# Result turns and last rows of a graph-attention and expert kernel, pipelined over pairs of node blocks

## The chip, the cores and the metric

The kernel runs on one core of a Trainium2 chip. The metric is device time in microseconds (us), the median of the runs shown. The engines are named as in the profile: PE is TensorE (PEld its weight loads), DVE is VectorE, ACT is ScalarE, POOL is GpSimd, SP is SyncE. A q behind an engine's name is its instruction queue: SPq DMA_DIRECT2D is SyncE issuing a transfer, and its duration is the time that the issue held the queue, not the time of the transfer.

## What is computed

6250 nodes with 256 features, 100,000 edges sorted by destination. After a layer norm, three transformer convolutions with 8 heads of 32 run one after another (the second and third share their weights); their result is added to x. A layer norm and a mixture of 8 experts with top-1 routing and a capacity follow, again added.

```
def transformer_conv(x, src, dst, edge_attr, p, heads, d):
    q, k, v = x @ Wq + bq, x @ Wk + bk, x @ Wv + bv          # n x heads x d
    e = edge_attr @ We
    alpha = sum(q[dst] * (k[src] + e)) / sqrt(d)
    w = softmax of alpha over the edges of one dst
    out = segment_sum(w * (v[src] + e), dst)
    xr = x @ Wskip + bskip
    beta = sigmoid(concat(out, xr, out - xr) @ Wbeta)
    return beta * xr + (1 - beta) * out
x = x + conv(conv(conv(layernorm(x))))
x = x + experts(layernorm(x))      # argmax of the gate, position by cumsum, w1, relu, w2, times the probability
```

## The kernel before

The nodes are padded to 50 blocks of 128, handled as 25 pairs (`PAIRS`), in 5 rounds (`LOOPS`) of 5 pairs (`EU`). The program is a sequence of stages, and each engine runs its own written-out order of them, joined by semaphores:

- **Setup** (0 to 103 us of the profiled execution). Edge lists are loaded by indirect DMAs of GpSimd. SyncE sends small tables through DRAM: the block tables go out (L637), come back shifted (L641, L644), VectorE makes the boundary tables from them (from L1219), and these go out (L650). Only when they have landed does SyncE go on to the first turn. The table of expert slots, `slots_dram` (8192 rows of 514 floats), must be zero before rows are scattered into it: GpSimd issues eight zero fills for that, of some 2 MB each, right after its indirect loads (L809), in front of turn 0, and at the end of turn 0 a fill of one word per row with "no row here" (L814), 8192 words of 4 bytes.
- **Turn 0**: a layer norm of every pair, transposes, and the products with the weights of layer 0. SyncE loads the weights (`turn`, L657 on) and the rows (`rows_of`, L670).
- **Edge stage**, once per layer: gathers of k and v rows by GpSimd (L798), scores, softmax and sums on the other engines, results in `acc`. Its last instruction is ScalarE's copy at L933, which counts `acc_done`.
- **Result turn**, after the edge stages of layers 0 and 1. Per pair, VectorE's `epilogue` (L1299 to L1316) divides by the denominators, adds the edge term, forms z as a row sum with `wA` (product L1307, TENSOR_REDUCE L1308, bias L1309), waits for ScalarE's Exp (`mixing`, L832), mixes with the skip rows `xr`, and writes `hin`. TensorE transposes `hin` (L987) into `psG` and `psT`, ScalarE copies that to `hT` (L843), TensorE multiplies with the weights (L996, sixteen 128x512 products and eight narrow ones per pair), and VectorE takes the products out one pair later (`take`, L1344 to L1347) for GpSimd to store (L777, L778). `make_weights` (L1330 to L1334, five VectorE instructions over the new weights) stands behind the first pair's epilogue and gates the first transposes.
- **Last rows**, after the third edge stage: the same epilogue and in addition the residual, a layer norm (bn_stats, bn_aggr, a Sqrt on ScalarE, the scaling on VectorE), transposes, gate logits, and every fifth pair the routing of ten blocks (`route_1`, `route_2`, from L1535 and L1548), after which GpSimd scatters ten blocks of rows into `slots_dram` (L504). New and old pairs are already interleaved in its `slot(p)`. Exp and Sqrt alternate on ScalarE for each pair, with a table load (ACT_TABLE_LOAD) at each change.
- **Experts** (from about 4760 us), which the change leaves alone.

`edges` on VectorE ends with a wait for `acc_done`, then the wait for the epilogue's vectors (`e_in`) and the sum `wA` (L1506). SyncE waits for `acc_done` too before it loads these vectors (L673, L675), the new weights (L657, L658), the next vectors (L660, L662) and the first rows (L670).

## Time and profile before

| | us |
|---|---|
| median of 3 runs | 5227.49 (5226.73 to 5229.02) |
| profiled execution | 5236.58 |
| its span | 5234.9 |
| busy: PE, DVE, POOL, ACT | 4436.7, 4184.0, 2827.9, 2518.0 |

The tables of stretches ("windows") give for each stretch its length, then for each engine busy time and number of instructions, then the granted TensorE clock, the busy share of the DMA engines and the GB/s that they moved. Rows of the timeline give the start, the time (of a merged row from the first start to the last end), the engine, the line, the operation, what it writes and reads, its shape and number, and in brackets the idle time in front of it with what ended it. The page's list of DMA issues gives the queue, the number, the KB of each and the median time to landing.

### The profile page before, as it was taken

To read this page: it belongs to the slowest core of one execution; us is meant where nothing else is said; L and a number is where in the kernel's file an instruction comes from. 1 tells how busy PE (TensorE), PEld (TensorE's weight loads), DVE (VectorE), ACT (ScalarE), POOL (GpSimd) and SP (SyncE) were. 2 spreads that over 40 slices of the span, in tenths; PEclk is the share of its full clock that TensorE was granted. 3 is DMA by queue.
4 is the path that set the end of the run, shared out by engine and by line. 5 is a ranking of instruction groups with operands and counts; after the bars stand their busy time and mean duration, and the time that the engine had idled before them with its cause. 6 is when DMAs were issued, how large, how long until landed. Compare 5 with 4: busy or idle time off the path is not lost.

```text
span 5234.9 us, 107059 instructions
## 1 busy us (share of the span) xinstructions
PE 4436.7 (85%) x20495; PEld 3178.9 (61%) x20496; DVE 4184.0 (80%) x9994; ACT 2518.0 (48%) x6986; POOL 2827.9 (54%) x2941
## 2 busy tenths in 40 slices
PE   1978999999988889999999878899999999336998
PEld 0446667776764467677777644677677776224676
DVE  2549999999978789999999888799999998683344
ACT  0116666666640156666666501566666665332221
POOL 1127777777741277777777511777777776012111
PEclk9989999999999999999999999999999999557999
DMA  7458888888863388888888643888888887333221
GB/s 170 143 144 255 256 253 254 250 256 254 258 192 131 138 256 253 251 254 254 257 254 253 199 141 129 253 253 256 253 252 251 252 257 224 98 109 117 93 79 43
DMA packets 564105, 1079.08 MB, mean 206 GB/s; under 512 B 115447, under 2 KB 355891, under 8 KB 564016
## 3 DMA queue, kind: packets, MB, share of 16 engines
q0 software_dynamic: 246160, 805.26, 49.4%
q1 hardware_dynamic: 317856, 272.91, 17.7%
q14 instruction: 67, 0.55, 0.0%
q8 instruction: 22, 0.36, 0.0%
HBM read 957.81 MB, written 124.42 MB: 207 GB/s over the span
## 4 chain that ended last, share of the span: by engine, by line
issue 23%; PE 22%; DVE 22%; POOL 22%; DMA 7%; DVEq 2%; ACT 1%; SPq 1%; POOLq 0%; ACTq 0%
POOL s_ring L798 21%; PE psQ L996 5%; DVE s_W L1469 5%; DMA s_ring<-kv_dram,s_idxb 4%; PE psQ L572 4%; PE psA L1080 4%; PE psQ L1024 2%; PE psT L586 2%; PE psA L586 2%; DVE s_prod L1389 1%; DVE s_ring L1344 1%; DVE s_ring L1345 1%; DMA s_W<-meta_dram 1%; DVE s_prod L1395 1%; DVE s_M L1446 1%
## 5 line engine op out<-in xcount | busy, mean ns | idle before, releaser
L798 POOL DMA_INDIRECT s_ring<-kv_dram,s_idxb x2640 | 2568.9, 973 | 933.8 <-issue 841.7
L1080 PE MATMUL psA<-s_W,s_G 128*128 128x272 f32 x5280 | 1420.6, 409 | 118.7 <-DVE psA L1482 112.2
L1024 PE MATMUL psQ<-s_qring,s_OH 128*128 128x264 f32 x5280 | 1422.6, 402 | 85.1 <-DVE s_prod L1395 47.2
L1024 PEld LDWEIGHTS psQ<-s_qring,s_OH 128*128 128x128 f32 x5280 | 938.9, 193 | 297.0 <-issue 102.0
L1080 PEld LDWEIGHTS psA<-s_W,s_G 128*128 128x128 f32 x5280 | 905.3, 191 | 351.8 <-issue 161.0
L1389 DVE TENSOR_TENSOR s_prod<-psQ,s_ring 128x1024 f32<-128x1024 f32 x660 | 804.8, 1219 | 270.0 <-DMA s_ring<-kv_dram,s_idxb 118.9
L1469 DVE TENSOR_TENSOR s_W<-s_ring,s_PP 128x256 f32<-128x256 f32 x2640 | 947.1, 421 | 33.8 <-PE psA L1080 11.9
L855 ACT ACTIVATE s_G<-s_iota_r,s_ndl 128x128 f32<-128x128 f32 x2640 | 864.5, 391 | 10.7 <-PE psA L1004 10.7
L1404 DVE TENSOR_REDUCE s_alpha<-s_prod 128x32 f32<-128x1056 f32 x660 | 827.0, 1253 | 23.6
L908 ACT ACTIVATE s_acc<-psA x1320 | 518.0, 392 | 554.2 <-PE psA L1067 533.7
L870 ACT ACTIVATE s_OH<-psG 128x512 f32<-128x512 f32 x660 | 394.6, 598 | 620.5 <-PE psG L1013 620.5
L996 PE MATMUL psQ<-s_ring,s_OH 128*128 128x512 f32 x1200 | 557.1, 607 | 36.1 <-ACT s_OH L843 34.8
L777 POOL DMA_DIRECT2D kv_dram<-s_ring x75 | 53.2, 709 | 714.3 <-DVEq L1351 714.3
L1013 PE MATMUL psG<-s_ident,s_G 128*128 128x128 f32 x2640 | 415.9, 280 | 25.8 <-ACT s_G L863 8.9
L863 ACT ACTIVATE s_G<-s_G 128x512 f32<-128x512 f32 x660 | 413.2, 626 | 15.8
L996 PEld LDWEIGHTS psQ<-s_ring,s_OH 128*128 128x128 f32 x1200 | 218.0, 192 | 271.4 <-issue 218.1
L1013 PEld LDWEIGHTS psG<-s_ident,s_G 128*128 128x128 f32 x2640 | 302.0, 141 | 89.9 <-issue 43.0
L515 POOL DMA_INDIRECT out<-s_ring x64 | 67.5, 1055 | 397.9 <-DVE s_ring L618 330.8
L1067 PE MATMUL psA<-s_noughts 128*128 128x1 bf16 x1320 | 222.4, 169 | 0.0
L605 DVE TENSOR_TENSOR s_W<-psA,s_acc 128x256 f32<-128x256 f32 x32 | 13.6, 425 | 261.1 <-PE psA L586 260.3
L572 PE MATMUL psQ<-s_ring,s_G 128*128 128x466 f32 (+1 forms) x512 | 213.1, 577 | 0.8 <-ACT s_ring L529 0.8
L504 POOL DMA_INDIRECT slots_dram<-s_ring,s_prod x50 | 57.4, 1148 | 270.3 <-DVEq L1570 256.5
(252 smaller groups left out, 4275.4 us busy)
## 6 DMA issues: line engine op xcount, KB each, us to landing
s_qring<-qx_dram SPq DMA_DIRECT2D x1320, 132.0 KB
s_ring<-kv_dram,s_idxb POOLq DMA_INDIRECT x2640, 3.7
qx_dram<-s_ring POOLq DMA_DIRECT2D x75, 521.0 KB, 4.4
kv_dram<-s_ring POOLq DMA_DIRECT2D x75, 512.0 KB, 3.2
s_G<-qx_dram SPq DMA_DIRECT2D x75, 257.0 KB, 2.8
s_ring<-slots_dram SPq DMA_DIRECT2D x8, 2056.0 KB, 8.8
s_res<-res_dram SPq DMA_DIRECT2D x165, 64.5 KB
slots_dram<-s_zt POOLq DMA_DIRECT2D x4, 2064.0 KB, 28.2
```

What stands on the lines that cost most here:

```text
L572: last = pe.matmul(psQ[:, q % 4, 0:n], w1[:, r, c, f * P:(f + 1) * P], xsT[:, c, at:at + n], start=(c == 0), stop=(c == 1))
L798: pool.indirect_dma_start(kv[:, an.r, t, :], None, kv_dram, bass.IndirectOffsetOnAxis(ap=idxb[:, an.r, t:t + 1], axis=0)).then_inc(kv_in[a ...
L855: act.activation(G[:, x.r, x.i * J + j, :], iota_r[:, :], ACT.Abs, bias=ndlV[:, ds(x.t + j, 1)]).then_inc(s["g_abs"], 1)
L863: act.activation(flat, flat, ACT.Relu, bias=1.0, scale=-1.0).then_inc(s["g_ready"], 1)
L908: act.activation(here, psA2[:, ds(other, 1), 0:HEADS * AW].rearrange("p b w -> p (b w)"), ACT.Copy).then_inc(s["retired"], 1)
L996: last = pe.matmul(sums, hT[:, n, c, :], weights(c), start=(c == 0), stop=(c == 1))
L1013: last = pe.transpose(psG[:, j * P:(j + 1) * P], G[:, x.r, x.i * J + j, :], ident[:, :])
L1024: last = pe.matmul(psQ[:, j, 0:QW], OH[:, j, :], qring[:, 2 * x.i + h, :], start=True, stop=True)
L1080: last = pe.matmul(here, G[:, q.r, q.i * J + j, :], W[:, q.half, j, :, :].rearrange("p h w -> p (h w)"), start=False, stop=True, skip_grou ...
L1389: dve.tensor_tensor(prod[:, :, :, 0:HD], split(psQ[:, :, 0:D]), split(kv[:, x.r, x.tiles, 0:D]), ALU.mult).then_inc(s["k_used"], 1)
L1404: dve.tensor_reduce(alpha[:, x.r, x.i * J * HEADS:(x.i + 1) * J * HEADS] .rearrange("p (j h) -> p j h", j=J), prod[:, :, :, :], AX, ALU.ad ...
L1469: last = dve.tensor_tensor(W[:, x.half, j, :, 0:HD], kv[:, x.r, x.i * J + j, D:2 * D].rearrange("p (h d) -> p h d", h=HEADS), PP[:, x.r, x ...
```

## The change

Five parts.

1. **Fills.** The zero fills leave GpSimd's queue and the setup. There are now eight fills of two transfers each, of 1 MB, half of them issued by ScalarE at the start of the first result turn and half at the start of the second. The one-word fill is issued by ScalarE at the start of the last rows.
2. **Vectors ahead.** SyncE loads the epilogue's vectors and the next turn's vectors when the edge stage's last q product is out, not after `acc_done`; VectorE forms `wA` before it waits for `acc_done`.
3. **Result turn over three pairs.** VectorE's slot works on the sums of pair p, the mixing of pair p-1 and the products of pair p-2. ScalarE takes over the row sum (two Copy instructions with an accumulated output and the bias inside Exp) and the product (1-beta)*out; the subtraction xr-out goes. ScalarE's order per pair is: scaled sums of the old pair, copies of its transposed rows, then the row sums of the new pair.
4. **Last rows** the same way; one Sqrt serves two pairs, and the normalised rows are written by ScalarE, two pairs at a time. TensorE's logits alternate between two places in PSUM.
5. The routing follows the pairs' later logits (`routed`, `counted`), over `PAIRS + 4` slots.

```diff
@@ POOL @@
-            pool.wait_ge(s["zt_ready"], 1)
-            FR_ = SLOT_ROWS // FILLS
-            for i in range(FILLS):
-                for at, n in ((0, D), (D, D + 2)):
-                    pool.dma_start(by_part[:, i * FR_:(i + 1) * FR_, at:at + n],
-                                   zt[:, 0:n].unsqueeze(1).to_broadcast([P, FR_, n])).then_inc(s["zero_st"], 16)
             turn(0)
-            pool.wait_ge(s["zero_st"], FILLS * 32)
-            pool.wait_ge(s["nowhere_set"], 1)
-            pool.dma_start(by_part[:, :, AT_TOK:AT_TOK + 1],
...
@@ names @@
-        FILLS = 4
+        FILLS = 8
+        FILL = SLOT_ROWS // FILLS
+        def rooted(p):
+            return 2 <= p < PAIRS and p % 2 == 0 or p == PAIRS
+        def normed(p):
+            if p == PAIRS + 1:
+                return [PAIRS - 1]
+            return [p - 3, p - 2] if p % 2 == 1 and 3 <= p <= PAIRS else []
+        shown = [min(p for p in range(PAIRS + 4) if (m + 1) * EU - 1 in normed(p)) for m in range(LOOPS)]
+        routed = {p + 1: m for m, p in enumerate(shown)}
@@ SP @@
-                sp.wait_ge(s["acc_done"], l + 1)
+                sp.wait_ge(s["q_ready"], (l + 1) * STEPS + SB)
                 held(sp)
+            next_vectors(0)
             turn(0)
...
                 epilogue_weights(l)
+                next_vectors(l + 1)
+                sp.wait_ge(s["acc_done"], l + 1)
+                held(sp)
                 turn(l + 1)
@@ ACT @@
+            def z_of(it, r, rows_in):
                 act.wait_ge(s["z_ready"], it + 1)
-                act.activation(ez[:, :], zc[:, :], ACT.Exp, scale=-1.0).then_inc(s["z_exp"], 1)
+                for n in range(2):
+                    act.activation(tw[:, n, :], tw[:, n, :], ACT.Copy, accum_out=zr[:, n:n + 1]).then_inc(s["z_sum"], 1)
+                act.wait_ge(s["z_sum"], it * 2 + 2)
+                act.wait_ge(xr_in[r], rows_in)
+                for n in range(2):
+                    last = act.activation(ez[:, n:n + 1], zr[:, n:n + 1], ACT.Exp, bias=xr[:, r, n, 0:1], scale=-1.0)
+                last.then_inc(s["z_exp"], 1)
+            def scaled_sums(it, own):
+                act.wait_ge(s["beta_ready"], it + 1)
+                for n in range(2):
+                    last = act.activation(t2[:, n, :], own[:, n, :], ACT.Identity, scale=omb[:, n:n + 1])
+                last.then_inc(s["u_done"], 1)
+            def result_turn(l):
+                for i in range(FILLS // 2):
+                    at_row = (l * (FILLS // 2) + i) * FILL
+                    for at, n in ((0, D), (D, D + 2)):
+                        act.dma_start(by_part[:, ds(at_row, FILL), at:at + n],
+                                      zt[:, 0:n].unsqueeze(1).to_broadcast([P, FILL, n])).then_inc(s["zero_st"], 16)
...
+                def round_(m, first):
+                    for r in range(EU):
+                        if r:
+                            scaled_sums(l * PAIRS + m * EU + r - 1, ov_of[r - 1])
+                            old_turned(m, r - 1)
...
+                        z_of(l * PAIRS + m * EU + r, r, ((l + 1) * LOOPS + m + 1) * 16)
@@ ACT, last rows @@
+            act.wait_ge(s["zero_st"], FILLS * 32)
+            act.dma_start(by_part[:, :, AT_TOK:AT_TOK + 1],
+                          nowhere[:, :].bitcast(F32).unsqueeze(1).to_broadcast([P, SLOT_ROWS, 1]),
...
+            for p in range(PAIRS + 4):
                 q = p - 1
                 if 0 <= q < PAIRS:
-                    deviations(PAIRS + q)
+                    scaled_sums((LAYERS - 1) * PAIRS + q, ovs[q % 2])
+                for g in normed(p):
+                    act.wait_ge(s["ln_ready"], g // 2 + 1)
...
+                        last = act.activation(y[:, n, :], x2[:, n, :], ACT.Identity, bias=nmr[:, g % 2, n:n + 1],
+                                              scale=rstd2[:, g % 2, n:n + 1])
+                    last.then_inc(s["h_ready"], 1)
                 if p < PAIRS:
-                    mixing((LAYERS - 1) * PAIRS + p)
+                    z_of((LAYERS - 1) * PAIRS + p, p % EU, (LAYERS * LOOPS + p // EU + 1) * 16)
+                for g in normed(p):
+                    for n in range(2):
+                        turned((LAYERS * PAIRS + g) * 2 + n, n)
...
+                if rooted(p):
+                    act.wait_ge(s["ln_var"], PAIRS + (p + 1) // 2)
+                    act.activation(sd2[:, :, :], ve2[:, :, :], ACT.Sqrt).then_inc(s["ln_sd"], 1)
@@ DVE, result turn @@
+                def slot(m, r):
...
+                    if new:
+                        ea.inc(dve.tensor_scalar(den[:, :, :], two[:, :, :, HD], 1e-16, None, ALU.add))
+                        ea.inc(dve.reciprocal(rden[:, :, :], den[:, :, :]))
+                        ea.inc(dve.tensor_tensor(tew[:, :, :], two[:, :, :, HD + 1], rden[:, :, :], ALU.mult))
+                        ea.inc(dve.tensor_tensor(split(ova), two[:, :, :, 0:HD], bc(rden[:, :, :]), ALU.mult))
+                        dve.wait_ge(s["z_sum"], p * 2)
+                        ea.inc(dve.tensor_tensor(split(tw), split(over(we_bc)), bc(tew[:, :, :]), ALU.mult))
+                    if old:
+                        dve.wait_ge(s["z_exp"], q + 1)
+                        eb.inc(dve.tensor_scalar(zb[:, :], ez[:, :], 1.0, None, ALU.add))
+                        eb.inc(dve.reciprocal(beta[:, :], zb[:, :]))
+                        dve.tensor_tensor(omb[:, :], ez[:, :], beta[:, :], ALU.mult).then_inc(s["beta_ready"], 1)
+                    if out_:
+                        take(l + 1, mt, rt_, 0)
+                    if old:
+                        dve.wait_ge(s["u_done"], q + 1)
+                        dve.wait_ge(s["tr_done"], (q + PAIRS) * 2 + 2)
+                        for n in range(2):
+                            last = dve.scalar_tensor_tensor(hin[:, rq, n, :], xr[:, rq, n, 1:], beta[:, n:n + 1],
+                                                            t2[:, n, :], ALU.mult, ALU.add)
+                        last.then_inc(s["h_ready"], 1)
+                    if new:
+                        ea.inc(dve.tensor_tensor(ova, ova, tw, ALU.add))
+                        dve.tensor_tensor(tw, ova, over(wA), ALU.mult).then_inc(s["z_ready"], 1)
+                    if out_:
+                        take(l + 1, mt, rt_, 1)
+                        taken(l + 1, mt, rt_)
```

VectorE's slot of the last rows has the same order, with these in it: the logits of two pairs in the slots behind a `normed` one, one reciprocal and one product `nmr` for two pairs in a `normed` slot, then the mixing, the residual, bn_stats, bn_aggr and the variance of pair p-1, and at the end `route_2` and `route_1` where `routed` says so.

## Rows read from the trace of the kernel before

**Rows 1.** Windows: length, busy of PE, PEld, DVE, ACT, POOL, clock, DMA.
```profile
33.00:82.00 49.00, 4.93 (x24) 4.25 (x24) 5.46 (x24) 0.00 (x0) 7.19 (x6) 1.00 1.02 265
...
131.00:352.00 221.00, 211.43 (x698) 108.92 (x696) 116.95 (x337) 26.47 (x78) 34.03 (x48) 1.00 0.41 138
...
1580.30:1813.00 232.70, 214.53 (x701) 111.14 (x702) 204.66 (x484) 21.45 (x74) 34.14 (x48) 0.99 0.38 131
...
4471.50:4730.00 258.50, 72.90 (x293) 61.05 (x294) 204.18 (x724) 88.36 (x145) 47.56 (x40) 0.50 0.35 109
```

**Rows 2.** Timeline of the setup and the start of turn 0.
```profile
23.69 1.31 SPq L637 DMA_DIRECT2D meta_dram<-s_W  x3
...
31.73 8.46 POOL L809 DMA_DIRECT2D slots_dram<-s_zt  x7
33.48 14.95 SPq L641 DMA_DIRECT2D s_W<-meta_dram  x4
...
79.52 0.17 DVE L1219 TENSOR_TENSOR s_W<-s_W 110x8 f32<-110x8 f32 x1 [42.38 <-DMA s_W<-meta_dram]
...
81.63 16.66 SPq L650 DMA_DIRECT2D tab_dram<-s_W  x5
...
101.83 1.15 POOL L809 DMA_DIRECT2D slots_dram<-s_zt  x1 [61.64 <-issue]
102.54 0.86 SPq L657 DMA_DIRECT2D s_ring<-in_wcat  x2
...
122.73 0.75 DVE L1275 BATCH_NORM_STATS2 s_stats<-s_G 128x6 f32<-128x256 f32 x2 [34.08 <-DMA s_G<-in_x]
```

**Rows 3.** Timeline, last product taken in a turn and first scores after it.
```profile
351.80 0.16 DVE L1347 TENSOR_TENSOR s_ring<-psA,s_wx 128x9 f32<-128x9 f32 x1
...
381.25 1.23 DVE L1389 TENSOR_TENSOR s_prod<-psQ,s_ring 128x1024 f32<-128x1024 f32 x1 [28.74 <-DMA s_ring<-kv_dram,s_idxb]
...
1812.53 0.16 DVE L1347 TENSOR_TENSOR s_ring<-psA,s_wx 128x9 f32<-128x9 f32 x1
...
1830.12 1.23 DVE L1389 TENSOR_TENSOR s_prod<-psQ,s_ring 128x1024 f32<-128x1024 f32 x1 [13.95 <-DMA s_ring<-kv_dram,s_idxb]
```

**Rows 4.** Timeline, head of the first result turn.
```profile
1558.56 0.40 ACT L933 ACTIVATE s_acc<-psA 128x272 f32<-128x272 f32 x1 [0.41 <-PE psA L1080]
...
1560.83 0.86 SPq L657 DMA_DIRECT2D s_ring<-in_wcat  x2
...
1571.97 0.69 DVE L1307 TENSOR_TENSOR s_W<-s_W,s_wA 128x512 f32<-128x512 f32 x1 [4.06 <-DMA s_G<-qx_dram]
...
1580.33 0.68 PE L987 MATMUL psG<-s_ident,s_ring 128*128 128x128 f32 x2 [21.81 <-DVE s_wx L1334]
```

**Rows 5.** Timeline, VectorE's row sum in a result turn.
```profile
1789.94 0.69 DVE L1308 TENSOR_REDUCE s_zr<-s_W 128x2 f32<-128x512 f32 x1
```

**Rows 6.** Page's list of DMA issues: the zero fills and the one-word fill.
```profile
slots_dram<-s_zt POOLq DMA_DIRECT2D x4, 2064.0 KB, 28.2
slots_dram<-s_nowhere POOLq DMA_DIRECT2D x1, 32.0 KB, 20.2
```

**Rows 7.** Timeline, SyncE's issues held while expert weights load.
```profile
4742.17 0.73 SPq L469 DMA_DIRECT2D s_ring<-in_w  x1
...
4742.94 3.07 SPq L471 DMA_DIRECT2D s_acc<-in_b  x1
```

**Rows 8.** Timeline, one slot of the last rows: table load, Exp, VectorE's wait.
```profile
4485.31 1.28 ACT L832 ACT_TABLE_LOAD   x1
...
4486.60 0.20 ACT L832 ACTIVATE s_ez<-s_zc 128x2 f32<-128x2 f32 x1
...
4486.84 0.17 DVE L1588 TENSOR_SCALAR s_zb<-s_ez 128x2 f32<-128x2 f32 x1 [3.06 <-ACT s_ez L832]
```

**Rows 9.** Timeline: `route_2` and the ten scatters behind it, first and last.
```profile
4600.50 0.23 DVE L1548 TENSOR_REDUCE s_prod<-s_prod 128x10 f32<-128x80 f32 x1
...
4605.22 0.99 POOL L504 DMA_INDIRECT slots_dram<-s_ring,s_prod  x1 [40.59 <-DVEq L1570]
...
4618.11 2.29 POOL L504 DMA_INDIRECT slots_dram<-s_ring,s_prod  x1 [0.30 <-issue]
```

More of the change, by code:

```diff
@@ L1358, in round_ @@
                         if r > 0:
-                            take(m, r - 1, first)
+                            stored(0, m, r - 1, first)
+                            for n in range(2):
+                                take(0, m, r - 1, n)
+                            taken(0, m, r - 1)
                         elif not first:
-                            take(m - 1, EU - 1, isinstance(m, int) and m == 1)
+                            stored(0, m - 1, EU - 1, isinstance(m, int) and m == 1)
+                            for n in range(2):
+                                take(0, m - 1, EU - 1, n)
@@ L1663, in _ @@
             dve.wait_ge(s["gate_in"], 3 * 16)
-            for p in range(PAIRS + 2):
+            for p in range(PAIRS + 4):
                 slot(p)
-            route_2(LOOPS - 1)
             moe_dve(dve)
```

324 lines of the change are left out of this document (175 added, 149 removed).

## The prediction, made before the changed kernel was run

> **What bounds the kernel now.** I read the page first, for the stages, and then the windows of the stages that the change touches, because its busy shares are means over stages with different limits. The three edge stages (the first from 381 to 1559 us [rows 3, 4]) and the experts are not touched; what can move is the setup, the start and end of turn 0, the two result turns and the last rows.
>
> In the setup no engine is the bound. From 33 to 82 us the DMA engines are full (share 1.02, 265 GB/s) and no engine is busy for more than 8 us of the 49 [rows 1]. The timeline says what with and who suffers: GpSimd issues seven zero fills from 31.73 us on, and SyncE's four reads of a 3 KB table, issued from 33.48 us, hold its queue for 14.95 us and end VectorE's wait only at 79.52 us; five small table writes then hold it for 16.66 us; SyncE reaches the weights of turn 0 at 102.54 us, when the eighth fill has just been issued, and the first rows arrive at 122.73 us [rows 2].
>
> Turn 0 shows what TensorE's side of a turn needs: 221.0 us for 25 pairs, 211.4 of them TensorE's, so 8.84 us for a pair. The result turn does the same products at the same clock (0.99) and takes 232.7 us, 9.31 for a pair, with VectorE busy for 204.7 us and TensorE for 214.5 [rows 1]. So VectorE's epilogue holds it, but TensorE is only 0.47 us per pair behind: this is the reader's main figure, for it caps what a shorter epilogue can bring. In the last rows TensorE is idle (72.9 of 258.5 us); VectorE has 204.2, and in a plain slot it waits 3.06 us for Exp, which stands on ScalarE behind a Sqrt, the copies and a table load [rows 1, 8].
>
> **1. Fills out of the setup.** The meta writes are issued by 25.0 us and the reads behind them start at 33.48 [rows 2]: 2640 elements of 4 bytes in 8.5 us with no fill beside them, 3.2 ns each and a fixed part in it. Four reads of 440 elements are then some 5.7 us plus 2 for latency, 7.7 us (estimated from that row): VectorE starts at 41.2 in place of 79.5, 38.3 us less. The five writes (2200 elements) need 7 us plus 2 of issue, 9 in place of 20.9 (81.63 to 102.54), 11.9 less. Sum 50.2. Its ends: 20 if the small elements are what is slow (only part of the reads' wait goes), 57 if they cost only latency. I take 50, since the row nearest to it is the unburdened write. Next, from the weights' issue to the first rows: 20.2 us now (102.54 to 122.73), and 11.1 in the result turn, where no fill runs (1560.83 to 1571.97) [rows 2, 4]: 9.1 less.
>
> The page of the Trainium skill "DMA: Bandwidth & Descriptors", section "Queues, rings and completion order", says that each DMA engine serves the queues that have work in turn, a packet at a time. By that rule, which the held small reads agree with, nothing is freed for good: the same megabytes will stand beside whatever loads run where they are now issued.
>
> **2. One-word fill out of turn 0's end.** From the last take to the first scores it is 29.3 us after turn 0 (351.96 to 381.25) and 17.4 after the first result turn (1812.69 to 1830.12) [rows 3]; the difference, 11.9 us, is what 8192 four-byte writes with a landing of 20.2 us [rows 6] cost in front of the first gathers. It goes. Ends 8 and 12.
>
> **3. Result turns, steady part.** VectorE loses the reduce (0.69 [rows 5]), the subtraction and the small bias addition, gains one small product: 9.31 falls to about 8.0. ScalarE gains two row sums, two Exp and two scalings of 256 columns, some 2.5 us of a pair in which it is busy for 0.9 (21.45 over 25 [rows 1]). Copies first on ScalarE means that TensorE finds `hT` as early as in turn 0. So TensorE's 8.84 is next: at most 0.47 times 25, 11.7 us; I take 10 in each turn, for the first pairs fill the pipeline. Ends 0 (the new cross-engine loop is no shorter) and 11.7.
>
> **4. Result turns, head.** Now it is 21.4 us from `acc_done` (1558.96) to the first transposes (1580.33) [rows 4]. VectorE starts some 6 us earlier, but the weights still load only after `acc_done`, so without fills I would expect 18. The fills are what decides. ScalarE issues 8 transfers, 8192 elements of 1 KB, before its first row sum. SyncE's queue shows that an issue is held when enough is outstanding: with some 2,800 elements issued within 5 us, a load of 4 KB is held for 3.07 us, where the megabyte ahead of it took 0.73 [rows 7]. So ScalarE can hand off some 2,000 elements and must wait while 6.3 MB drain, with about 2 MB of SyncE's loads between them, at the 265 GB/s of rows 1: 31 us. Behind that: row sums 0.7, a table load 1.28 [rows 8], two Exp 0.45, VectorE's three small steps 0.7, scalings 0.8, mixing 0.9: transposes at +36, 14.6 later than now. Meanwhile VectorE and TensorE have nothing to do; nothing covers it. Ends: +18 (never held, transfers invisible) and +67 (GpSimd's last fill was held 61.64 us [rows 2]). Per turn +14.6 - 10 = +4.6, twice +9.2.
>
> **5. Vectors ahead.** Hidden in both result turns by the weights; nothing taken. If its cover went it would be worth those 6 us.
>
> **6. Last rows.** A plain slot now is about 10.5 us with 3.06 of waiting, so 7.5 of work [rows 8]. The reduce, the subtraction, the two scalings and the bias go (1.9), two small products come (0.3), and steps that were interleaved with another pair's now follow on their own results (some nine times 0.12): 7.2. In every second slot VectorE waits for the logits of two pairs, whose copies and products run one behind the other on ScalarE and TensorE, about 2.2 us: 8.3 on average. Routing adds 3.9 (4600.50 to about 4604.4 [rows 9]) plus 1.8 (seven linked steps of some 0.26) in five slots, 1.15 a slot, of which the waits hide 0.3: 9.15. Now it is 258.5 / 25 = 10.34 [rows 1]. So 24 slots give 28.6 us. Against it: `route_2` of rounds 0 and 2 comes two slots later (slots 9 and 19 in place of 7 and 17), and the wait for its ten scatters (4605.22 to 4620.40 and a landing, 19 us [rows 9]) in slots 11 and 21 comes after about 13.8 us: 5.5 each, 11. Two more slots in the drain: 2.3. And the one-word fill: if ScalarE's queue is held in proportion (6,100 of 8,192 elements of 20.2 us [rows 6], 15 us), the first Exp comes 7 us later than now. Sum -28.6 + 11 + 2.3 + 7 = -8.3; ends -35 and +15.
>
> On the table loads that one root for two pairs saves: the row shows a load of 1.28 us and Exp 0.01 us behind it [rows 8]. The Trainium skill ("ScalarE: Activation LUTs", "What ACT_TABLE_LOAD costs") gives a switch as 1.28 us and a drain of about 1.38. By the page the 25 or so loads saved would free 66 us of ScalarE, by the row 32; the row decides, and since VectorE sets the slot in my sum neither changes it.
>
> **The sum.** -50.2 - 9.1 - 11.9 + 9.2 - 8.3 = -70.3 us against the profiled execution's 5236.6, so 5166.3; that execution is 9.1 above the median of the runs, which gives 5157. The case's own range is 5135 to 5180.
>
> **Rivals.**
> *ScalarE is not held.* An issue returns in about half a microsecond whatever is outstanding. For: SyncE's two weight loads do (0.86 for both [rows 2]); against: rows 7. Then only the shared DMA engines count: the weights' 1.9 MB at half of 265 GB/s take 15 us, `make_weights` 5, the next pair's slot 5, transposes at +25, 11 less per turn than in my sum, and the last rows lose their 7: 5157 - 29 = 5128.
> *The small transfers are slow by themselves.* For: their elements are 8 bytes, and at 82 us most fills had drained, yet the writes still took 20.9 us. Against: the 8.5 us for 2640 elements. The setup gives 20 in place of 50: 5187.
> *The turns keep their period.* The loop VectorE, ScalarE, VectorE, TensorE is longer in steps; if a row sum on ScalarE stands in front of a copy in each pair, 9.31 stays: 5157 + 20 = 5177.
> *Slower.* ScalarE stands in its queue at the head of both result turns for as long as the fills last, and these crawl beside SyncE's loads. With a hold H the total is 5157 + 2 (H - 31). It passes the time before from H = 66 us; GpSimd took 70 us to issue its eight (31.73 to 101.83 [rows 2]), but for twice the bytes. At H = 80 it is 5255. It decides only if 8.4 MB run below about 125 GB/s.
>
> **Chances.** The forecast 0.50, not held 0.22, small transfers slow 0.11, period kept 0.10, slower 0.04, rest (mixes of these) 0.03. Eight in ten: 5110 to 5188. A difference of 0.2%, some 10 us, is about what a measurement of this kernel can tell from none. Faster 0.95, same 0.01, slower 0.04.
>
> **What would show it.** Setup: the weights of turn 0 issued near 52 us, not 103. Turn 0's end: some 17 us to the first scores. Result turn: the eight issues on ScalarE's queue, together near 30 us, and the first transposes near +36; then 8.9 us from pair to pair. Last rows: a long issue of the one-word fill, waits of VectorE for DMA in slots 11 and 21, slots of 7 and 9 us in turn. It would be wrong if the issues are short, or if the small tables still take 60 us.

## The result, and where the time went

The changed kernel takes 5135.9 us (median of four runs, 5135.5 to 5140.4), the kernel before on the same chip 5228.3 (5226.7 to 5229.7): ratio 0.9828, 95% interval 0.9817 to 0.984. The forecast was 5157 with a range of 5110 to 5188: the sign and the range hold, and the change brings 21 us more than I wrote. The total alone would not decide between the theories: it lies closer to the rival "not held" (5128) than to the forecast. The rows below do.

I cut both traces at the same events and subtracted. `acc_done` is the end of an edge stage, "first gather" GpSimd's first of the next stage, `den` VectorE's first step of a slot.

| stretch | before | after | difference | forecast |
|---|---|---|---|---|
| start to first transposes of turn 0 | 130.2 | 67.8 | -62.4 | -59.3 |
| turn 0, to the last product taken | 221.6 | 221.5 | -0.1 | 0 |
| from there to the first gather | 16.7 | 9.1 | -7.6 | -11.9 |
| edge stages, three | 3570.7 | 3570.5 | -0.2 | 0 |
| heads of the result turns, two | 42.5 | 62.3 | +19.8 | +29.2 |
| rest of the result turns, two | 465.0 | 444.0 | -21.0 | -20 |
| turns' ends to the first gathers, two | 18.2 | 18.1 | -0.1 | 0 |
| `acc_done` to the first `den` of the last rows | 6.9 | 11.1 | +4.2 | +7 |
| first `den` to the last | 247.4 | 217.3 | -30.1 | -17.6 |
| from there to the end | 515.8 | 512.4 | -3.4 | +2.3 |
| span | 5234.9 | 5134.1 | -100.8 | -70.3 |

(The forecast's own entry for the last rows is their four terms -28.6, +11, +2.3 and +7.) The profiled execution of before was 8 us above its median and that of after on its median; a second profile of before, below, has a setup 8.4 us shorter.

The page's windows of after, for the stages of [rows 1] (first the window, its length, then busy PE, PEld, DVE, ACT, POOL, the granted clock, DMA share and GB/s):

```profile
67.80:289.30 221.50, 212.07 (x700) 109.63 (x700) 117.83 (x341) 26.48 (x78) 34.17 (x48) 1.00 0.41 137
1488.60:1519.80 31.20, 0.00 (x0) 0.00 (x0) 10.82 (x23) 2.69 (x9) 0.00 (x0) 0.54 1.03 318
1519.80:1742.30 222.50, 213.11 (x700) 109.93 (x700) 171.90 (x432) 68.82 (x242) 34.52 (x48) 0.99 0.42 145
4404.40:4625.00 220.60, 68.49 (x280) 57.78 (x280) 175.92 (x610) 121.21 (x317) 34.38 (x32) 0.50 0.42 121
```

The result turn is now as long as turn 0 (222.5 and 221.5): VectorE has fallen from 204.66 to 171.90 and TensorE is the bound. The second line is the turn's head: 31 us in which TensorE does nothing and the DMA engines are full.

Setup, the answer to [rows 2]: SyncE's queue, then VectorE. The reads of the small table are held for 2.67 us in place of 14.95, the table writes for 2.42 in place of 16.66, and the turn's weights go out at 50.99 in place of 102.54.

```profile
32.85 2.67 SPq L665 DMA_DIRECT2D s_W<-meta_dram  x4
...
39.48 2.42 SPq L674 DMA_DIRECT2D tab_dram<-s_W  x5
49.62 0.38 SPq L679 DMA_DIRECT2D s_qring<-in_we  x1
...
50.99 0.91 SPq L687 DMA_DIRECT2D s_ring<-in_wcat  x2
...
37.37 0.17 DVE L1299 TENSOR_TENSOR s_W<-s_W 110x8 f32<-110x8 f32 x1 [1.34 <-DMA s_W<-meta_dram]
...
60.31 0.75 DVE L1355 BATCH_NORM_STATS2 s_stats<-s_G 128x6 f32<-128x256 f32 x2 [13.81 <-DMA s_G<-in_x]
```

Head of the first result turn, the answer to [rows 4]: ScalarE with its queue, then VectorE, then TensorE.

```profile
1488.61 0.40 ACT L999 ACTIVATE s_acc<-psA 128x272 f32<-128x272 f32 x1 [0.40 <-PE psA L1160]
1488.77 26.35 ACTq L877 DMA_DIRECT2D slots_dram<-s_zt  x8
1515.53 0.42 ACT L853 ACTIVATE s_W<-s_W 128x256 f32<-128x256 f32 x1 [26.52 <-issue]
...
1499.23 0.42 DVE L1382 TENSOR_TENSOR s_wB<-s_qring 128x256 f32<-128x256 f32 x1 [6.64 <-DMA s_ring<-in_bcat]
...
1516.56 0.69 DVE L1459 TENSOR_TENSOR s_W<-s_qring,s_tew 128x512 f32<-128x512 f32 x1 [11.63 <-ACT s_W L853]
...
1519.83 0.69 PE L1067 MATMUL psG<-s_ident,s_ring 128*128 128x128 f32 x2 [31.26 <-DVE s_ring L1476]
```

ScalarE has nothing to wait for (`<-issue`) and yet does not reach its row sum for 26.5 us: it stands in its own eight issues. VectorE waits 11.63 us for that row sum, and TensorE 31.26 us for VectorE. The first two issues return at once, and from the third on each is held (durations in ns, the first two issues, then the third):

```profile
L877 ACTq DMA_DIRECT2D slots_dram<-s_zt x2: 445/448/450, 1488.8 to 1489.4; - x2
...
L877 ACTq DMA_DIRECT2D slots_dram<-s_zt x1: 4088/4088/4088, 1490.0 to 1490.0; - x1
```

Turn 0's end, the answer to [rows 3]: the last product taken and the first scores.

```profile
289.26 0.16 DVE L1395 TENSOR_TENSOR s_ring<-psA,s_wx 128x9 f32<-128x9 f32 x1
...
306.89 1.23 DVE L1520 TENSOR_TENSOR s_prod<-psQ,s_ring 128x1024 f32<-128x1024 f32 x1 [16.92 <-DMA s_ring<-kv_dram,s_idxb]
```

Last rows: VectorE's waits from 4390 to 4640 us (in total, times, longest).

```profile
DVE s_qring L1698 <- PE psQ L1226: 17.2, 24, 2.2
DVE s_W L1752 <- DMA slots_dram<-s_ring,s_prod: 16.8, 2, 8.6
DVE s_den L1713 <- DMA s_qring<-in_gate_b: 10.2, 1, 10.2
```

And the timeline at the first of the two stalls, in slot 11 as forecast; the other, of 8.24 us, is in slot 21.

```profile
4504.39 0.88 DVE L1752 SCALAR_TENSOR_TENSOR s_W<-s_G,s_beta,s_W 128x256 f32<-128x256 f32 x2 [8.58 <-DMA slots_dram<-s_ring,s_prod]
```

Exp, which cost VectorE 3.06 us in a plain slot [rows 8], is all but gone. In the kernel before, between 4464 and 4720 us, it was the first line of that list, and no wait for a scatter stood in it:

```profile
DVE s_zb L1588 <- ACT s_ez L832: 47.4, 19, 3.1
```

What is left is the wait for logits, two long stalls for scatters, and one wait for the gate's loads at the start.

### The profile page after: what moved, and what is told of

Same layout as the page of the kernel before. It is cut to its first block, busy times and chain, and to the rows that moved or that the text cites. A ratio compares the mean times of both kernels' runs of the same rounds, so it can differ in the third digit from the quotient of the medians.

```text
span 5134.1 us, 107446 instructions
## 1 busy us (share of the span) xinstructions
PE 4439.8 (86%) x20495; PEld 3179.4 (62%) x20496; DVE 4095.6 (80%) x9797; ACT 2655.9 (52%) x7523; POOL 2812.5 (55%) x2932
## 4 chain that ended last, share of the span: by engine, by line
PE 30%; issue 24%; POOL 18%; DVE 17%; DMA 6%; DVEq 2%; ACT 1%; ACTq 1%; POOLq 0%; SPq 0%
POOL s_ring L828 18%; PE psQ L1076 11%; DVE s_W L1600 6%; PE psA L1160 5%; DMA s_ring<-kv_dram,s_idxb 4%; PE psQ L596 4%; PE psQ L1104 3%; PE psA L610 2%; PE psT L610 2%; DVE s_prod L1520 1%; PE psA L1076 1%; ACTq L877 1%; DVE s_prod L1526 1%; DVE s_M L1577 1%; DVE s_F L1575 1%
## 5 line engine op out<-in xcount | busy, mean ns | idle before, releaser
L1600 DVE TENSOR_TENSOR s_W<-s_ring,s_PP 128x256 f32<-128x256 f32 x2640 | 947.3, 421 | 33.9 <-PE psA L1160 11.9
L921 ACT ACTIVATE s_G<-s_iota_r,s_ndl 128x128 f32<-128x128 f32 x2640 | 866.3, 391 | 10.5 <-PE psA L1084 10.4
L1076 PEld LDWEIGHTS psQ<-s_ring,s_OH 128*128 128x128 f32 x1200 | 217.9, 192 | 260.5 <-issue 217.8
L1392 DVE TENSOR_TENSOR s_ring<-psQ,s_ring 128x512 f32<-128x512 f32 x150 | 103.8, 692 | 155.4 <-PE psA L1076 155.1
## 6 DMA issues: line engine op xcount, KB each, us to landing
kv_dram<-s_ring POOLq DMA_DIRECT2D x75, 512.0 KB, 3.2
```

Source lines behind the costliest of these rows:

```text
L921: act.activation(G[:, x.r, x.i * J + j, :], iota_r[:, :], ACT.Abs, bias=ndlV[:, ds(x.t + j, 1)]).then_inc(s["g_abs"], 1)
L1076: last = pe.matmul(sums, hT[:, n, c, :], weights(c), start=(c == 0), stop=(c == 1))
L1600: last = dve.tensor_tensor(W[:, x.half, j, :, 0:HD], kv[:, x.r, x.i * J + j, D:2 * D].rearrange("p (h d) -> p h d", h=HEADS), PP[:, x.r, x ...
```

## The experiments

All are variants of the changed kernel but the last. Their stretches, cut as above ("head": `acc_done` to the first transposes; "rest": from there to the last product; all in us):

| kernel | start | to gather | head 1 | rest 1 | head 2 | rest 2 | to `den` | slots | end | median |
|---|---|---|---|---|---|---|---|---|---|---|
| changed | 67.8 | 9.1 | 31.2 | 222.5 | 31.1 | 221.5 | 11.1 | 217.3 | 512.4 | 5135.9 |
| fills_back | 127.8 | 14.9 | 16.2 | 221.5 | 17.2 | 221.5 | 4.3 | 217.8 | 512.0 | 5169.0 |
| fills_pool | 68.9 | 9.2 | 18.9 | 221.5 | 18.3 | 222.8 | 11.3 | 219.2 | 510.2 | 5114.9 |
| fills_spread | 68.2 | 9.2 | 17.5 | 222.3 | 16.2 | 221.5 | 12.6 | 218.4 | 510.3 | 5109.8 |
| spread_merged | 69.0 | 9.3 | 16.9 | 222.9 | 16.4 | 222.9 | 4.4 | 217.9 | 512.1 | 5098.6 |
| merged_gate | 70.0 | 9.4 | 16.9 | 222.9 | 16.3 | 222.0 | 0.9 | 217.8 | 512.1 | 5099.6 |
| vectors_back | 67.7 | 9.4 | 34.7 | 222.2 | 35.3 | 222.3 | 16.3 | 217.4 | 510.2 | 5153.4 |
| sums_first | 69.2 | 9.2 | 31.5 | 238.9 | 32.3 | 238.2 | 11.6 | 218.1 | 512.5 | 5174.4 |
| more_roots | 69.0 | 9.2 | 32.0 | 222.6 | 31.8 | 222.3 | 12.8 | 222.1 | 513.1 | 5146.1 |
| more_work | 67.2 | 8.5 | 31.3 | 223.0 | 31.9 | 222.7 | 10.5 | 222.8 | 511.8 | 5141.8 |
| half_scatters | 67.3 | 9.4 | 31.6 | 222.2 | 31.4 | 222.2 | 11.4 | 206.0 | 504.4 | 5117.8 |
| before, again | 121.8 | 15.2 | 20.8 | 232.6 | 20.6 | 232.9 | 6.2 | 247.4 | 515.9 | 5225.8 |

A single edge stage takes from 1185.0 to 1195.5 us over these traces, and the sum of the three from 3563.9 to 3575.1, without order. So a difference of some 6 us between two of the totals says nothing, and I read each experiment in its own stretches. The kernel before, run beside the variants, took 5231.2 us with the first four, 5234.3 with merged_gate, vectors_back, sums_first and more_roots, and 5226.8 with the others, so medians of different groups differ by a few us for that reason too.

**The fills where they were** (fills_back)

```diff
@@ POOL @@
+            FR_ = SLOT_ROWS // 4
+            for i in range(4):
+                for at, n in ((0, D), (D, D + 2)):
+                    pool.dma_start(by_part[:, i * FR_:(i + 1) * FR_, at:at + n],
...
             turn(0)
+            pool.dma_start(by_part[:, :, AT_TOK:AT_TOK + 1],
...
@@ ACT, result_turn and last rows @@
-                        act.dma_start(by_part[:, ds(at_row, FILL), at:at + n],
...
-            act.dma_start(by_part[:, :, AT_TOK:AT_TOK + 1],
```

> The changed kernel with its fills where they were before: GpSimd issues the eight zero fills in the setup and the one-word fill at the end of turn 0; ScalarE issues none. Everything else is the change. Theory (the heads of the result turns are late because of the fills): setup +62.4 and first gathers +7.5 us come back; each result turn's first transposes come at about +18 us after acc_done in place of +30.8, 12.8 less, twice 25.6; the last rows' first Exp some 4.5 us earlier. Sum +39.8 on 5135.9, about 5176. Rival (the heads are late because the new loop of VectorE and ScalarE is long, whatever the fills): the heads stay at +30 and the time is about 5201.

Measured: 5169.0 us (5158.7 to 5171.2), ratio to before 0.9872 (0.9856 to 0.9889). The setup is 60.0 us longer and the first gather 5.8, the heads are 15.0 and 13.9 shorter, the `den` of the last rows 6.8 earlier. The theory stands: the heads are late because of the fills, and moving them is worth 60.0 + 5.8 - 28.9 - 6.8 = 30.1 us net; by the medians it is 33, and 30 when each kernel is taken against the kernel before of its own group. What is left of the change without them is 5231.2 - 5169.0 = 62 us, from the turns and the last rows.

**The same fills from another queue** (fills_pool): the same eight transfers behind `acc_done`, issued by GpSimd.

```diff
@@ POOL @@
+            def fills(l):
+                pool.wait_ge(s["acc_done"], l + 1)
+                for i in range(FILLS // 2):
...
+                        pool.dma_start(by_part[:, ds(at_row, FILL), at:at + n],
...
                 edges(l)
+                fills(l)
                 turn(l + 1)
@@ ACT, result_turn @@
-                        act.dma_start(by_part[:, ds(at_row, FILL), at:at + n],
```

> The zero fills at the same place in the result turns (behind acc_done), but issued by GpSimd, so that ScalarE isn't held. Theory of the held queue: ScalarE's first row sum runs as soon as VectorE has it and the first transposes come near +20 to +24 in place of +30.8, 7 to 11 us less per turn, 5114 to 5122 in all. Rival (what delays the head is the traffic of the same 8.4 MB beside the weights): the first transposes stay at +28 to +31 and the time within 5 us of 5136.

Measured: 5114.9 us (5106.1 to 5118.9), 0.977 (0.9753 to 0.9786); heads of 18.9 and 18.3 us. Its timeline, GpSimd, ScalarE and VectorE:

```profile
1493.05 2.74 POOL L840 DMA_DIRECT2D slots_dram<-s_zt  x3 [30.28 <-ACT s_acc L1002]
1496.40 4.40 POOL L840 DMA_DIRECT2D slots_dram<-s_zt  x5 [0.62 <-issue]
...
1495.94 0.42 ACT L862 ACTIVATE s_W<-s_W 128x256 f32<-128x256 f32 x1 [3.62 <-DVE s_W L1486]
...
1505.81 0.48 ACT L866 ACTIVATE s_ez<-s_zr,s_G 128x1 f32<-128x1 f32 x2 [8.96 <-DMA s_G<-qx_dram]
...
1501.79 0.42 DVE L1385 TENSOR_TENSOR s_wB<-s_qring 128x256 f32<-128x256 f32 x1 [5.88 <-DMA s_ring<-in_bcat]
```

GpSimd hands off the same 8.3 MB in 7.1 us of issues; ScalarE's row sum runs at once. The megabytes themselves show only as Exp's 8.96 us for its rows, and the head grows from 16.2 (no fill) to 18.9. So of the 15 us that a head lost, 12.3 were the held queue and 2.7 the traffic: who issues decides, not what is moved. The page "DMA: Bandwidth & Descriptors" of the Trainium skill, section "Issuing engines are not separate DMA queues", says that issuing from several engines saves only the sequencer's time, which is usually small beside the transfer. By these rows it wasn't small here: 26.35 us on ScalarE, which had work waiting.

**One fill ahead of each round** (fills_spread)

```diff
@@ ACT, result_turn @@
                 with act.Fori(1, LOOPS) as m:
+                    at_row = l * (FILLS // 2 * FILL) + m * FILL - FILL
+                    for at, n in ((0, D), (D, D + 2)):
+                        act.dma_start(by_part[:, ds(at_row, FILL), at:at + n],
...
                     round_(m, False)
```

> ScalarE issues the zero fills one at a time (two transfers of 1 MB), each ahead of rounds 1 to 4 of a result turn, none at its head. Theory: the first transposes come at +18, 12.8 us less per turn, and 2 MB within 44 us of a round neither hold the queue nor slow the loads: about 5110. Rival (each pair of transfers holds ScalarE for the 8 us in which 2 MB drain, and VectorE's loop has no slack): 4 holds of 4 to 8 us per turn, 32 to 64 us in both turns against 25.6 gained, 5142 to 5175.

Measured: 5109.8 us (5108.7 to 5112.9), 0.9764 (0.9748 to 0.978). Heads 17.5 and 16.2, as without any fill, and the rests are unchanged (222.3, 221.5). The trace's answer for the line of the fills (duration min, median, max in ns):

```profile
L892 ACTq DMA_DIRECT2D slots_dram<-s_zt x8: 378/450/696, 1538.7 to 1670.7; - x8
...
DMA to landing us min/median/max: 6.4/10.9/12.7
```

Two at a time, an issue of 1 MB takes 0.45 us, as the first two of the changed kernel's eight did, against 3.3 in the median of all eight. The rival's 4 to 8 us for each hold is refuted.

**The word inside the fills** (spread_merged), on top of the last one

```diff
@@ POOL @@
+            pool.memset(zn[:, D:D + 1].bitcast(I32), NOWHERE).then_inc(s["nowhere_set"], 1)
@@ ACT @@
-                                      zt[:, 0:n].unsqueeze(1).to_broadcast([P, FILL, n])).then_inc(s["zero_st"], 16)
+                                      (zn if at else zt)[:, 0:n].unsqueeze(1).to_broadcast([P, FILL, n])
...
-            act.dma_start(by_part[:, :, AT_TOK:AT_TOK + 1],
...
+            act.sem_inc(s["nowhere_st"], 16)
```

> As the kernel with the fills spread over the rounds, and the one-word fill is gone: its word stands in the source of the second transfer of each zero fill. Theory (the one-word fill's 8192 small elements delay the gate's loads at the head of the last rows, where VectorE waited 10.2 us for them): the first density step comes some 4 us earlier, 4 us less than the spread kernel. Rival (the gate's loads are late by themselves, as the latency of loads issued after acc_done): the same time as the spread kernel within 1 us.

Measured: 5098.6 us (5098.0 to 5107.7), 0.9749 (0.9733 to 0.9765). The `den` of the last rows comes at 4.4 in place of 12.6 us, 8.2 less where I expected 4. VectorE's wait for the gate's loads, in this kernel:

```profile
DVE s_den L1714 <- DMA s_qring<-in_gate_b: 3.6, 1, 3.6
```

It was 10.2. So the one-word fill costs the head of the last rows 7 to 8 us through the DMA engines: ScalarE's issue of it was short. This and the version below are the fastest here, some 37 us under the changed kernel; 6.7 us of that are edge stages that were shorter in this trace.

**The gate's loads behind the first rows** (merged_gate), on top of that

```diff
@@ SP @@
             for p in range(PAIRS + EU):
+                if p == 1:
+                    for c in range(2):
+                        sp.dma_start(gw[:, c, :], a["gate_w"][c * P:(c + 1) * P, :]).then_inc(s["gate_in"], 16)
...
@@ DVE @@
             def logits(g):
+                if g == 0:
+                    dve.wait_ge(s["gate_in"], 3 * 16)
```

> As the kernel with the word merged into the spread fills (5098.6), and in the last rows SyncE issues the gate's loads behind the first two rows, while VectorE waits for them only ahead of its first logits. Theory (VectorE's wait for the gate's loads is all that is late at the head of the last rows): 1 to 4 us less, 5095 to 5098. Rival (the first rows are as late as the gate's loads): no difference, within 1 us.

Measured: 5099.6 us (5094.0 to 5101.1), 0.9744 (0.973 to 0.9758). In its stretch the theory holds: `den` at 0.9 in place of 4.4, and the slots behind it take the same 217.8, so 3.5 us are gained. The total was to be 5095 to 5098 and shows nothing of it; this trace's edge stages sum to 5.5 us more than those of spread_merged.

**The vectors loaded late again** (vectors_back)

```diff
@@ SP @@
                 edges(l)
+                sp.wait_ge(s["acc_done"], l + 1)
                 epilogue_weights(l)
-                next_vectors(l + 1)
-                sp.wait_ge(s["acc_done"], l + 1)
                 held(sp)
                 turn(l + 1)
+                next_vectors(l + 1)
...
             edges(LAYERS - 1)
+            sp.wait_ge(s["acc_done"], LAYERS)
             epilogue_weights(LAYERS - 1)
-            sp.wait_ge(s["acc_done"], LAYERS)
```

> The changed kernel with the epilogue's weights loaded only after acc_done and the small vectors behind the turn's weights, as before. Theory (VectorE waits for ScalarE's held row sum anyway, 11.6 us of it): no change in the result turns, and under 2 us in all, 5134 to 5138; what moves in the setup is at most 1 us. Rival (VectorE's first slot is on the path): 4 to 6 us more in each result turn, 5144 to 5148.

Measured: 5153.4 us (5148.9 to 5155.3), 0.9849 (0.9835 to 0.9863). Both theories miss: the heads grow by 3.5 and 4.2 us and the last rows' by 5.2, 12.9 of the 17.5 between the medians; the edge stages of this trace hold another 3. Its ScalarE and VectorE:

```profile
1502.61 0.42 DVE L1636 TENSOR_TENSOR s_wA<-s_qring 128x256 f32<-128x256 f32 x1 [15.28 <-DMA s_qring<-in_wbeta]
...
1491.46 29.78 ACTq L877 DMA_DIRECT2D slots_dram<-s_zt  x8
1521.65 0.42 ACT L853 ACTIVATE s_W<-s_W 128x256 f32<-128x256 f32 x1 [29.95 <-issue]
```

VectorE is some 11 us late and still not on the path, as I had it: it waits another 7.2 us for ScalarE's row sum. But the broadcast loads now stand among the fills, and the hold of ScalarE's queue is 29.8 in place of 26.4 us: the cover that I named grew with the load. What they are worth in a head without fills was not measured. In the last rows there is no cover: VectorE waits 19.0 us for `in_wbeta` there.

**Row sums ahead of the copies** (sums_first)

```diff
@@ ACT, round_ @@
                             scaled_sums(l * PAIRS + m * EU + r - 1, ov_of[r - 1])
-                            old_turned(m, r - 1)
...
                         z_of(l * PAIRS + m * EU + r, r, ((l + 1) * LOOPS + m + 1) * 16)
+                        if r:
+                            old_turned(m, r - 1)
+                        elif not first:
+                            old_turned(m - 1, EU - 1)
```

> The changed kernel with ScalarE's work in the result turns in another order: row sums and Exp of the next pair ahead of the copies of the transposed rows of the last. Theory (TensorE sets the period at 8.75 us, so what stands ahead of the copies is paid): row sums 1.2, Exp and its table load 1.5 to 1.7 stand in front of the copies, the period grows by 1 to 2.5 us, 50 to 125 us in both turns: 5186 to 5260. Rival (the copies have slack, as the transposed rows of a pair come early): within 5 us of 5136.

Measured: 5174.4 us (5171.2 to 5179.0), 0.9893 (0.9877 to 0.9909). The rests of the turns are 238.9 and 238.2, 16.5 us longer each, 0.66 for a pair. TensorE's waits from 1550 to 1720 us, of the changed kernel and of this one:

```profile
PE psQ L1076 <- ACT s_OH L870: 6.7, 20, 0.3
```

```profile
PE psQ L1078 <- ACT s_OH L870: 17.0, 18, 1.0
```

So the mechanism is right, TensorE waits for the copies behind the row sums, but 0.6 us per pair and not the 1 to 2.5 of my expectation: most of the row sums lies beside the transposes (row sums from 1628.05, transposes from 1628.23), and this stretch shows no table load between its Copy, Exp and Identity. The turn's period is then 9.34 us (its transposes at 1628.23 and 1637.57), about the 9.31 of [rows 1], where the changed kernel has 8.75; the rest of the turn as a whole is 6.7 and 5.5 us longer than in the kernel before (232.2 and 232.8). This is the rival "period kept", made to happen: all that the result turns gain in their steady part hangs on this order of two steps on ScalarE.

**More table loads** (more_roots)

```diff
@@ ACT, last rows @@
                     act.activation(sd2[:, :, :], ve2[:, :, :], ACT.Sqrt).then_inc(s["ln_sd"], 1)
+                elif p < PAIRS:
+                    act.wait_ge(s["zt_ready"], 1)
+                    act.activation(spare[:, p:p + 1], zt[:, 0:1], ACT.Sqrt)
```

> The changed kernel, and in the last rows ScalarE also takes a root of one element in each slot that has none of its own, so that two tables are loaded for every pair as before the change (some 13 more loads of Sqrt's table and 13 of Exp's). Theory (VectorE sets the slots of 8.3 us, ScalarE has 121 of 221 us busy): of 26 loads by 1.28 us most lies in idle time, 0 to 10 us more, about 5140. Rival (ScalarE's chain from root to Exp to copy stands in each slot, and this is why the last rows gained 29 us where 8 were forecast): 2.6 us for each of 13 slots, some 33 us more, 5169.

Measured: 5146.1 us (5145.4 to 5152.5), 0.984 (0.9824 to 0.9855). Twenty-six more loads, 33 us of ScalarE, cost 4.8 us in the slots. ScalarE's groups (count, busy us, mean ns, idle before): the loads of this kernel, then those of the changed one.

```profile
L858 ACT ACT_TABLE_LOAD x24 | 30.8, 1283 | 0.4
...
L1040 ACT ACT_TABLE_LOAD x13 | 16.7, 1283 | 0.2
L1037 ACT ACT_TABLE_LOAD x12 | 15.4, 1283 | 0.2
```

```profile
L1036 ACT ACT_TABLE_LOAD x12 | 15.4, 1283 | 0.2
L857 ACT ACT_TABLE_LOAD x11 | 14.1, 1283 | 0.2
```

VectorE sets the slot; one root for two pairs is worth some 5 us, not 33. As in the prediction, no row shows the drain of the Trainium skill ("ScalarE: Activation LUTs", "What ACT_TABLE_LOAD costs") beside the 1283 ns: the idle time ahead of 24 loads is 0.4 us in all.

**Work in front of the logits** (more_work)

```diff
@@ DVE, slot @@
                 if before:
+                    for i in range(2):
+                        dve.wait_ge(s["spare"], before[0] + i)
+                        dve.tensor_tensor(spare[:, :, :], over(wA), over(wA), ALU.mult).then_inc(s["spare"], 1)
                     logits(before[0])
```

> The changed kernel, and in the last rows VectorE does two products of 512 columns into a spare tile (0.7 us each, linked, 1.5 us) ahead of the logits of every second slot, 13 times. Theory (VectorE waits some 2.8 us there for the logits, so the work is hidden, as routing is): 0 to 4 us more in all. Rival (the wait moves along with VectorE's own steps, so nothing is hidden): 13 by 1.5, 19 us more, from the first density step to the last 236 in place of 217.3.

Measured: 5141.8 us (5141.1 to 5144.1), 0.9839 (0.9822 to 0.9855). Ten of the thirteen lie between the first `den` and the last, 1.4 us each and some 14 us of work, and the stretch grows by 5.5. VectorE's waits:

```profile
DVE s_W L1756 <- DMA slots_dram<-s_ring,s_prod: 16.5, 2, 8.5
...
DVE s_qring L1699 <- PE psQ L1227: 7.4, 15, 0.7
```

The wait for logits falls from 17.2 to 7.4 us: some six tenths of the added work are hidden there. The 5.5 us are more than the 0 to 4 that I expected, and far from the rival's 19.

**Five scatters in place of ten** (half_scatters), which leaves out the other half of the rows' scatters

```diff
@@ POOL @@
-                for j in range(CB):
+                for j in range(SC):
@@ DVE @@
-                        dve.wait_ge(sc_done[par], q // EU // 2 * (CB * 16))
+                        dve.wait_ge(sc_done[par], q // EU // 2 * (SC * 16))
```

> The changed kernel with only the first five of the ten scatters of each round in the last rows (half of the rows never reach their slots; the experts compute on zeros there). Theory (VectorE's two stalls of 8.58 and 8.24 us in slots 11 and 21 are GpSimd's issue of ten scatters and the landing of the last): GpSimd needs some 7 us less per round, the stalls fall to 1 to 3 us each, and from the first density step to the last it is 203 to 206 us in place of 217.3; behind the last slot about 7 us less. Rival (the stalls are the traffic or the landing of rows 64 to 128 KB, not the issue): the stalls stay above 5 us each. Whatever the experts' stage does with zeros is not looked at.

Measured, one run: 5117.8 us; the slots take 206.0 and the end 504.4, 11.3 and 8.0 less. In the changed kernel the ten scatters run from 4485.60 to 4498.96, 1.3 us each (first and last of them), and here there is one wait left:

```profile
4485.60 1.32 POOL L528 DMA_INDIRECT slots_dram<-s_ring,s_prod  x1 [120.45 <-DVEq L1691]
...
4497.98 0.98 POOL L528 DMA_INDIRECT slots_dram<-s_ring,s_prod  x1 [0.31 <-issue]
```

```profile
DVE s_W L1753 <- DMA slots_dram<-s_ring,s_prod: 2.2, 1, 2.2
```

The edit halves the issues and the bytes at once, so it does not part the two by itself; the times within it do. From the last issue's end to VectorE going on it is 5.4 us with ten scatters (4498.96 to 4504.39) and 5.4 with five (4493.14 to 4498.52), and one issue follows the other by 1.3 us in both. What the five fewer scatters took off is their issue, 6.5 us. So each stall is GpSimd's issue of the scatters with the landing of the last behind it, as forecast. In the changed kernel the DMA engines are full during that landing, and most of the bytes are SyncE's loads and stores of rows (1.3 MB beside 0.5 MB of the scatters):

```profile
4499.00:4504.40 5.40, 3.52 (x16) 3.12 (x16) 0.01 (x1) 2.81 (x7) 0.00 (x0) 0.50 1.01 333
```

The landing took as long with five scatters and a DMA share of 0.47, so that load is not what made it long. The stalls gave back 14.6 us of waiting, of which 11.3 show; VectorE's wait for logits grew from 17.2 to 21.9 us.

**The kernel before, again** (before_again)

> The kernel before, profiled a second time, nothing changed. If its three edge stages (1190.1, 1187.3 and 1193.3 us in the first profile) take one of a few lengths by chance at each execution, they come out differently here by up to 6 us each, and setup, turns and last rows come out the same within 1 us. If they are properties of the kernel, each comes out as it was within 1 us. The time lies between 5224 and 5240 either way.

Measured: 5225.8 us. Turns and last rows come out as in the first profile, within 1 us; the edge stages are 1189.1, 1190.9 and 1190.3, against 1190.1, 1187.3 and 1193.3. What I had wrong is the setup: 121.8 us in place of 130.2. GpSimd's last fill in the second profile, and VectorE's wait for the small table:

```profile
93.32 1.15 POOL L809 DMA_DIRECT2D slots_dram<-s_zt  x1 [53.53 <-issue]
...
75.44 0.17 DVE L1219 TENSOR_TENSOR s_W<-s_W 110x8 f32<-110x8 f32 x1 [38.71 <-DMA s_W<-meta_dram]
```

With fills in it the setup takes 121.8, 127.8 or 130.2 us (the third is fills_back), without them 67.2 to 70.0 in ten traces. The fills made it long, and also uneven. The bytes matter here: it is SyncE's small reads and writes that stand behind them, not the engine that issues them.

## Why the prediction was right or wrong, step by step

- **Setup (-50.2 and -9.1): right, and on the right ground; inside it two sizes miss and partly cancel.** Without the fills the small tables cost little more than their latency: VectorE starts at 37.37 in place of 79.52 [rows 2], 42.2 less with 38.3 forecast, and the weights go out at 50.99 with "near 52" written. The price of 3.2 ns for a small element was too high: the reads were issued in 2.67 us where 5.7 were written, the writes in 2.42 where 7 were. From the writes' first issue to the weights it is still 11.5 us (39.48 to 50.99) and not 9, so two misses of 3.9 and 2.5 us partly cancel. The stretch is 62.4 us shorter than in the first profile of before and 54.0 than in the second; the forecast's 59.3 lies between.
- **One-word fill at turn 0's end (-11.9): the wait right, its worth mis-sized.** The first scores come 17.5 us after the last product taken, as "some 17 us" said. But the edge stage did not keep its length behind them: from the first scores to `acc_done` it takes 1181.7 us (306.89 to 1488.61) in place of 1177.3 (381.25 to 1558.56), so 4.4 of the 11.8 are given back. Up to the first gather the gain is 7.6, 5.8 against fills_back, and that much is kept. Why the stage takes it back stays open.
- **Steady result turns (-10 each): right.** -9.7 and -11.3; TensorE became the bound, with 8.75 us from pair to pair, and ScalarE's order carries it (sums_first).
- **Heads (+14.6 each): right mechanism, one term too large.** The hold was to be 31 us and is 26.35. Its bytes were right; the drain ran at 318 GB/s and not at the 265 that I took from the setup [rows 1]. Measured +9.5 and +10.4. That ScalarE can hand off some 2,000 elements was right too: two issues of 1,024 elements returned at once, the third did not. The table load of 1.28 us behind the hold does not occur: between row sum and Exp there is none. "Not held" fell here, though not everywhere: the same issues on GpSimd's queue, or two by two, are not held.
- **Vectors ahead (0): wrong.** They are worth 3.9 us in a head and 5.2 in the last rows (vectors_back). The step called them hidden behind the weights; what hides them is ScalarE's hold, and they lengthen it.
- **Last rows (-8.3): right sign, the largest mis-sized term, -29.3.** The working has a slip: its own figures (7.5 - 1.9 + 0.3 + 1.1) give 7.0 for a slot's work and not 7.2. Measured are slots of 6.98 and 9.83 us in turn, so 7.0 is right, and the wait for logits in every second slot is 2.85 where 2.2 was written. Two slots take 16.82 us (4428.45 to 4445.27 between their `den`s), so 8.41 a slot with 8.3 forecast, and the stalls 16.8 us with 11 forecast, 5.8 worse: the scatters and their landing take 18.8 us (19 was written), but VectorE stands before them 10.2 us after the first issue and not 13.8 (4485.60 to 4495.81). The rest is better, in two places.
- **Routing and the first slots, within the last rows.** Routing was to add 0.85 us a slot. Slots 12 to 21 hold two routings and take 95.0 us (4507.18 to 4602.19), 86.8 without their stall of 8.24; ten plain ones are 84.1. So a routing costs 1.4 us of its 5.7, because the slots around it find their logits ready (from 4473 to 4520 us VectorE has no wait for logits at all): I had seen that wait as part of each slot's work and did not let routing fill it, and more_work shows that it can be filled. With four routings before the last `den` that is 5.4 in place of 20.4, 15 us. Slots 0 to 3 have no logits yet and take 24.05 us (4404.40 to 4428.45) in place of 33.6: 9.6 more. (24 by 8.41, -9.6, +5.4 and +16.8 make 214.4 of the 217.3.) Drain and experts gave 3.4 where 2.3 were to be lost.
- **The one-word fill's issue held (15 us, the first Exp 7 later): wrong mechanism, and the size right by luck.** The issue of its 8192 elements took 0.68 us. What came late was the gate's loads beside it, by about 7 us. The number of elements is no measure for a hold then; eight megabytes held the queue and 8192 words did not.

**The rivals.** "Not held" fails on the held issues of the head, "small transfers slow by themselves" on the setup, which gained 51.6 us up to the weights and not 20, "period kept" on the 8.75 us from pair to pair, and "slower" on a hold of 26.35 us.

I wrote that by arbitration in turns (Trainium skill, "DMA: Bandwidth & Descriptors", "Queues, rings and completion order") nothing is freed for good. In this trace it is mostly freed. The fills cost 60 us in the setup, 2.7 in a head once no engine stands in them (fills_pool), and nothing measurable in the middle of a turn (fills_spread), where the DMA share goes from 0.42 to 0.52.

**Open.** Why an edge stage takes anything from 1185 to 1195 us. And what exactly holds ScalarE's queue: issues of 1 MB ran free two at a time with 44 us between, and in a row of eight the third and all behind it were held; whether bytes or the number of issues decide was not sought.

## What to carry to other kernels

A large background transfer can be paid twice: by the engine that issues it, which stands in its queue, and by small transfers beside it on which another engine waits. In the heads here the first was 12.3 us and the second 2.7; in the setup the second was nearly all of some 60. So put it on a queue whose engine has nothing to do, or hand it off in pieces, one ahead of each round of a long loop, and not beside a chain of small transfers. Before you cost work as an addition to a slot, look for a wait of the same engine that it can fill, in that slot or in the ones that it delays. And where one engine serves two others in a software pipeline, the order of its steps is part of the period: first what the bound engine waits for.

## What the runs showed of the hardware that I had not expected

- Eight transfers of 1032 KB in a row held ScalarE's queue for 26.35 us, with the first two issued in 0.45 us each and the third in 4.1; the same eight took GpSimd 7.1 us to issue.
- Ten indirect scatters were issued by GpSimd 1.3 us apart, whether ten or five stood in a row, and a waiting engine went on 5.4 us after the last issue in both cases.
- One transfer of 8192 elements of 4 bytes (32 KB) was issued in 0.68 us, landed after 21.7, and delayed small loads beside it by about 7 us.
- A row sum by an accumulated output costs a second instruction on ScalarE, ACTIVATION_READ_ACCUMULATOR, of 0.19 us behind each copy of 0.42.
- In the head of a result turn the DMA engines moved 318 GB/s, in the setup before 265 at the same full share.
